# Gate weights of a mixture-of-experts stage: spread over partitions by a round trip through memory in place of matmuls with ones, with a new order of the work

**Trace summary.** One profiled execution on the slowest core, in us unless ns is written; L12 is line 12 of the kernel. 1 busy time (PEld: TensorE's weight loads), 2 busy tenths in 40 slices (PEclk: granted clock), 3 DMA queues, 4 the chain that ended last, 5 costly groups with the idle time before them and its releaser, 6 DMA issues.

```text
span 1846.0 us, 42505 instructions
## 1 busy us (share of the span) xinstructions
PE 1728.5 (94%) x13900; PEld 1265.8 (69%) x13900; DVE 1440.3 (78%) x4940; ACT 1306.4 (71%) x3834; POOL 966.0 (52%) x978
## 2 busy tenths in 40 slices
PE   3799999999999999999979999999999999999976
PEld 3466666666666677667645777777777777777755
DVE  6476776776776776776756899999999999999973
ACT  0477777776776766776746788888888888888862
POOL 3445544534544544544314566666666666666642
PEclk8799999999999999999989999999999999999975
DMA  8266456456556555556220000000000000000000
GB/s 115 43 111 127 97 107 128 98 107 126 100 108 123 102 109 121 104 107 120 67 62 1 1 6 6 4 6 6 6 6 4 6 6 6 6 4 6 6 5 7
DMA packets 138777, 105.16 MB, mean 57 GB/s; under 512 B 45184, under 2 KB 125888, under 8 KB 138560
## 3 DMA queue, kind: packets, MB, share of 16 engines
q1 hardware_dynamic: 131376, 101.32, 28.2%
q10 hardware_dynamic: 7184, 1.14, 0.6%
HBM read 70.31 MB, written 32.11 MB: 55 GB/s over the span
## 4 chain that ended last, share of the span: by engine, by line
PE 59%; DVE 23%; ACT 8%; issue 6%; ACTq 1%; DMA 1%; POOL 1%; DVEq 0%; POOLq 0%; SPq 0%
PE bank L596 42%; PE bank L758 11%; DVE st L1413 4%; PE bank L780 3%; DVE prob_t L1429 3%; DVE prob_t L1644 2%; DVE mv L1417 2%; PE bank L710 2%; ACT L1214 2%; ACT hid L1192 2%; DVE n L1429 2%; DVE ctx_sb L1306 2%; DVE prob L1554 1%; ACTq L1090 1%; DVE x_parts L1306 1%
## 5 line engine op out<-in xcount | busy, mean ns | idle before, releaser
L1108 ACT ACTIVATE prob<-bank,nmax 98x196 f32<-98x196 f32 x1024 | 421.4, 434 | 62.2 <-DVE nmax L1444 60.7
L499 POOL COPY hid<-x_sb 64x1568 f32<-64x1568 f32 x128 | 393.4, 3074 | 115.1 <-DVE y_a L1429 80.8
L1444 DVE TENSOR_REDUCE nmax<-bank 98x2 f32<-98x392 f32 x512 | 264.3, 557 | 99.7 <-PE bank L596 99.6
L1192 ACT ACTIVATE hid<-bank,b_c 128x392 f32<-128x392 f32 x512 | 274.3, 583 | 65.7 <-PE bank L596 63.1
L758 PEld LDWEIGHTS bank<-ident,prob 98*98 98x98 f32 x2048 | 178.9, 128 | 70.2 <-issue 35.8
L758 PE MATMUL bank<-ident,prob 98*98 98x98 f32 x2048 | 222.5, 252 | 0.9 <-DVE prob_t L1455 0.6
L1108 ACT ACTIVATION_READ_ACCUMULATOR prob<-bank,nmax 98x1 f32 x1024 | 222.6, 217 | 0.0
L596 PE MATMUL bank<-x_a,g_sb 64*98 64x196 f32 x2048 | 216.7, 340 | 6.1 <-ACT prob L1108 2.6
L596 PEld LDWEIGHTS bank<-x_a,g_sb 64*98 64x98 f32 x2048 | 159.6, 163 | 69.3 <-issue 54.7
L596 PE MATMUL bank<-x_parts,w_hi 128*128 128x392 f32 x512 | 194.1, 379 | 0.5 <-ACT hid L1192 0.3
L596 PE MATMUL bank<-prob_t,v_tok 98*64 98x392 f32 x1024 | 192.4, 496 | 0.7 <-DVE ctx_sb L1306 0.7
(11 more groups left out here) (242 smaller groups left out, 3787.3 us busy)
## 6 DMA issues: line engine op xcount, KB each, us to landing
x_sb<-in_x_dram SPq DMA_DIRECT2D x192, 196.0 KB, 5.8
ctx_scratch<-ctx_sb SPq DMA_DIRECT2D x128, 196.0 KB
ctx_r<-ctx_scratch SPq DMA_DIRECT2D x64, 392.0 KB, 4.4
v_scratch<-v_lin SPq DMA_DIRECT2D x32, 98.0 KB, 2.1
v_tok<-v_scratch SPq DMA_DIRECT2D x64, 49.0 KB
out_dram<-ctx_sb SPq DMA_DIRECT2D x64, 49.0 KB
hid<-in_L_ffn_W_dram SPq DMA_DIRECT2D x1, 512.0 KB
hid<-in_L_ffn_W_dram ACTq DMA_DIRECT2D x1, 512.0 KB
```

The source lines that it names most:

```text
L499: nc.gpsimd.tensor_copy(dst, src[:, :, :, HALF_PX * half:HALF_PX * (half + 1)])\
L1108: last = nc.scalar.activation(prob[c][0:CH, n * TOK:(n + 1) * TOK], bank[b][0:CH, i * TOK:(i + 1) * TOK], ACT.Exp, bias=nmax[c][:, n:n + 1 ...
L1192: nc.scalar.activation(hid[:, ep % 2, q % 4, :], bank[q % 2][:, 0:PAIR], ACT.Relu, bias=b1_c[:, q:q + 1]).then_inc(S["relu_done"], 1)
L1444: V.tensor_reduce(nmax[c][:, n:n + 3:2], bank[slot_banks("q", j, s // 2)[k % 2]][0:CH, 0:PAIR].rearrange("p (n t) -> p n t", n=2), AX_X, A ...
```

**Timings so far.**

| | before |
|---|---|
| time, median of 3 | 1850.86 us (1848.2 to 1854.36) |
| time of the profiled execution | 1847.7 us |
| its span in the trace | 1846.0 us |
| TensorE matmul busy | 1728.5 us (94%) |
| VectorE busy | 1440.3 us (78%) |
| ScalarE busy | 1306.4 us (71%) |
| GpSimd busy | 966.0 us (52%) |

**Task.**

```python
h = tok(x)                                             # (64, 196, 64)
h = h + attn0(layernorm(h))                            # 8 heads
x = layernorm(h)                                       # the block of the change:
gate_scores = einsum('bsd,ed->bse', x, Wg) + bg        # 8 experts
topk_scores, topk_idx = top_k(gate_scores, 2)
topk_probs = softmax(topk_scores)
combine = sum(topk_probs[..., None] * one_hot(topk_idx, 8), axis=-2)
for e in range(8):
    y = relu(x @ W1[e].T + b1[e]) @ W2[e].T + b2[e]    # hidden 256
    out = out + combine[..., e:e + 1] * y
h = h + out
h = h + attn1(layernorm(h))                            # linear attention, then an MLP with gelu
h = h + ffn1(layernorm(h))                             # routed: the 97 best tokens of 196
```

**Change tried.** The four matmuls of `spread_gate` and the four copies of `store_gate` go. The gate weights are no longer split into a rounded part and a rest. After the turn, eight rows (one an expert) of 392 float32 values are copied by ScalarE, and SyncE's queue writes them to memory (`write_comb`, 12.5 KB) and reads them back with two transfers, each of which puts four of the rows on 64 partitions (`spread_comb`). They land in `g_sb`, two buffers that the first stage used and the second stage before did not. `weigh` waits for both transfers instead of for the copies. The store of the output shares that queue, in a list of three steps. The lists of all engines are reordered: on VectorE `weigh` 0 and 1 move from the end of a pass to the start of the next, while `k_max`, `q_shift` and `lo_l2` move from the start to the end of the pass ahead; TensorE's and ScalarE's lists are turned likewise, and on GpSimd `sum_experts` moves down. The matrix `pick_r` is no longer made. The diff, cut:

```diff
+        comb_dram = nc.dram_tensor("comb_scratch", (NP, EXPERTS, PAIR), F32, kind="Internal").ap()
...
-        comb_t = sb("comb_t", [128, PAIR], F32R)
-
-        comb_b = prob[0][:, :].rearrange("p (q t) -> p q t", q=EP)
+        comb_t = sb("comb_t", [EXPERTS, PAIR])
+
...
-            for j in range(0, NP):
+            def write_comb(j):
+                wait_apart(sp, S["sp_waits"], S["comb_stored"], j + 1)
+                sp.dma_start(comb_dram[j], comb_t[:, :]).then_inc(S["comb_kept"], 16)
+
+            def spread_comb(j):
+
+                sp.wait_ge(S["comb_kept"], 16 * (j + 1))
+                if j < 2:
+                    sp.wait_ge(S["scores_ready"], 16 * NP)
+                else:
+                    sp.wait_ge(S["prod_done"], EP * (j - 1))
+                for r in range(2):
+                    src = comb_dram[j].rearrange("(q r) t -> r q t", r=2)[r].partition_broadcast(C)
+                    sp.dma_start(g_sb[j % 2][r * C:(r + 1) * C, :, :], src).then_inc(comb_ld[j % 2], 16)
+
+            def store_out(j):
                 sp.wait_ge(S["l3_fin"], j + 1)
                 for c in range(2):
                     dst = out.rearrange("(j m) (c p) d -> j c p m d", m=2, c=2)[j, c]
                     sp.dma_start(dst, o_sb[:, 2 * c:2 * c + 2, :]).then_inc(S["l3_stored"], 16)
+
+            def body2(i, live):
+
+                def at(lag, step, *args):
+                    if live(lag):
+                        step(i - lag, *args)
+
+                at(6, store_out)
+                at(1, spread_comb)
+                at(0, write_comb)
+
+            run_lagged(sp, NP, DEPTH, body2)
             sp.wait_ge(S["l3_stored"], 32 * NP)
...
-                at(3, sum_experts, 1)
-                at(3, sum_experts, 2)
-                at(3, sum_experts, 3)
+                at(4, base_attn)
                 at(1, rstd_pow, "m")
                 at(6, base_ffn)
                 at(3, rstd_pow, "3")
                 at(3, norm_apply, "3")
+                at(5, rstd_pow, "6")
                 at(3, rstd_pow, "4")
                 at(4, rstd_pow, "5")
-                at(5, rstd_pow, "6")
+                at(1, norm_apply, "m")
                 at(4, base_mlp)
-                at(1, norm_apply, "m")
+                at(2, sum_experts, 1)
                 at(6, route)
+                at(2, sum_experts, 2)
+                at(2, sum_experts, 3)
                 at(6, finish_pair)
-                at(3, base_attn)
...
-            def spread_gate(j, ep):
-
-                if ep == 0:
-                    pe.wait_ge(S["comb_stored"], j + 1)
-                else:
-                    pe.wait_ge(S["cb_stored"], EP * j + ep)
-                mm(bank[4][:, 0:PAIR], pick_r[:, ep, :], comb_t[:, :]).then_inc(S["cb_ready"], 1)
...
             def turn_xm(j):
-                at_least(pe, S["cb_stored"], EP * j)
+                at_least(pe, S["comb_stored"], j)
                 turn_norm(flat(y_m), bank[4], "ln_m", j, "xm_t")
...
+                at(2, ff1, 6)
+                at(1, turn_xm)
+                at(3, l1_q)
                 at(6, l3_out)
-                at(1, turn_xm)
                 at(2, ff1, 7)
+                at(4, l2_in, 0)
                 at(5, turn_l3)
-                at(4, l2_in, 0)
                 at(2, ff2, 2)
                 at(2, ff2, 3)
                 at(3, l1_kt)
+                at(5, l3_w)
                 at(1, gate_mm)
-                at(5, l3_w)
                 at(4, l2_in, 1)
                 at(1, ff1, 0)
+                at(5, l3_wi)
+                at(3, l1_g)
                 at(2, moe_out)
-                at(3, l1_g)
-                at(5, l3_wi)
                 at(4, l2_out)
                 at(1, ff1, 1)
                 at(3, l1_qm)
                 at(1, ff1, 2)
                 at(1, turn_gate)
-                at(5, l3_in, 0)
                 at(3, l1_mt)
                 at(1, ff1, 3)
-                at(1, spread_gate, 0)
+                at(5, l3_in, 0)
                 at(3, l1_attn)
                 at(1, ff1, 4)
-                at(1, spread_gate, 1)
                 at(1, ff2, 0)
                 at(1, ff2, 1)
-                at(1, spread_gate, 2)
                 at(2, turn_l1)
                 at(1, ff1, 5)
                 at(5, l3_in, 1)
                 at(3, turn_l2)
                 at(2, l1_k)
-                at(1, spread_gate, 3)
-                at(1, ff1, 6)
-                at(2, l1_q)
...
             def store_comb(j):
                 act.wait_ge(S["comb_ready"], j + 1)
-                at_least(act, S["cb_ready"], EP * j)
-                nc.scalar.activation(comb_t[:, :], bank[4][:, 0:PAIR], ACT.Copy).then_inc(S["comb_stored"], 1)
-
-            def store_gate(j, ep):
-                act.wait_ge(S["cb_ready"], EP * j + ep + 1)
-                at_least(act, S["prod_done"], EP * (j - 1) + ep + 1)
-                nc.scalar.activation(comb_b[:, ep, :], bank[4][:, 0:PAIR], ACT.Copy).then_inc(S["cb_stored"], 1)
+                at_least(act, S["comb_kept"], 16 * j)
+                nc.scalar.activation(comb_t[:, :], bank[4][0:EXPERTS, 0:PAIR], ACT.Copy).then_inc(S["comb_stored"], 1)
...
-                at(3, hi_l2)
-                at(1, store_gate, 3)
+                at(1, relu, 8)
+                at(1, relu, 9)
+                at(2, hi_l1)
+                at(1, relu, 10)
+                at(1, relu, 11)
+                at(5, l3_gelu, 1)
+                at(2, k_bias_add)
                 at(1, relu, 12)
                 at(1, relu, 13)
+                at(3, hi_l2)
                 at(2, k_exp)
+                at(2, q_exp)
                 at(1, relu, 14)
-                at(2, q_exp)
+                at(0, hi_xm)
                 at(1, relu, 15)
                 at(4, hi_l3)
-                at(0, hi_xm)
                 at(3, l2_gelu, 0)
                 at(4, router_bias)
                 at(3, l2_gelu, 1)
                 at(0, store_comb)
                 at(0, relu, 6)
                 at(0, relu, 7)
-                at(0, store_gate, 0)
                 at(4, l3_gelu, 0)
-                at(0, store_gate, 1)
-                at(0, relu, 8)
-                at(0, relu, 9)
-                at(0, store_gate, 2)
-                at(1, hi_l1)
-                at(0, relu, 10)
-                at(0, relu, 11)
-                at(4, l3_gelu, 1)
-                at(1, k_bias_add)
...
             def weigh(j, ep):
 
                 dve.wait_ge(S["ff2_ready"], EP * j + ep + 1)
-                dve.wait_ge(S["cb_stored"], EP * j + ep + 1)
                 if ep == 0:
+                    dve.wait_ge(comb_ld[j % 2], 32 * (j // 2 + 1))
                     at_least(dve, S["moe_ready"], j)
                 V.scalar_tensor_tensor(out=prod[:, ep, :], in0=bank[2 + ep % 2][:, 0:PAIR], scalar=b2_c[:, ep:ep + 1],
-                                       in1=comb_b[:, ep, :], op0=ALU.add, op1=ALU.mult).then_inc(S["prod_done"], 1)
+                                       in1=g_sb[j % 2][:, ep, :], op0=ALU.add, op1=ALU.mult).then_inc(S["prod_done"], 1)
...
                 L.link(V.reciprocal(gmax[:, :], gsum[:, :]))
-                L.link(tt(comb[:, :, :], gexp[:, :, :], gmax[:, :].unsqueeze(2).to_broadcast([CH, G, EXPERTS]),
+                at_least(dve, S["comb_ready"], j)
+                L.mark(tt(comb2[:, :, 0:EXPERTS], gexp[:, :, :], gmax[:, :].unsqueeze(2).to_broadcast([CH, G, EXPERTS]),
                           ALU.mult))
-                at_least(dve, S["comb_ready"], j)
-                L.link(V.tensor_copy(comb2[:, :, 0:EXPERTS].bitcast(F32R), comb[:, :, :]))
-                L.mark(tt(comb2[:, :, 32:32 + EXPERTS], comb[:, :, :], comb2[:, :, 0:EXPERTS], ALU.subtract))
                 L.end()
...
-                at(3, k_max)
-                at(3, q_shift)
+                at(6, add_b2)
+                at(2, weigh, 0)
+                at(2, weigh, 1)
+                at(3, q_norm)
                 at(6, select_tokens)
-                at(6, add_b2)
-                at(4, lo_l2)
-                at(0, norm_stats, "m")
-                at(3, q_norm)
-                at(2, weigh, 2)
                 at(1, lo_xm)
                 at(5, lo_l3)
+                at(2, weigh, 2)
+                at(0, norm_stats, "m")
                 at(2, weigh, 3)
                 at(3, store_k_t)
                 at(3, k_norm)
                 at(1, gate_scores)
                 at(2, add_experts)
+                at(5, store_w_i)
                 at(3, store_kx)
                 at(2, norm_stats, "3")
-                at(5, store_w_i)
                 at(1, gate_weights)
                 at(4, add_h4)
                 at(3, store_qm)
                 at(3, add_fx)
                 at(3, norm_stats, "5")
                 at(2, norm_apply, "4")
-                at(5, rank_tokens)
+                at(4, norm_apply, "6")
                 at(3, norm_apply, "5")
                 at(2, lo_l1)
-                at(1, weigh, 0)
-                at(1, weigh, 1)
```

(30 more changed lines are left out.)

**After the run.** Change in run time: +3.2%.

The changed kernel took 1909.39 us (1902.56 to 1917.98, four runs) beside 1849.66 us for the kernel before (four runs too): a ratio of 1.0317, with a 95% interval of 1.0299 to 1.0335. It is slower by 60 us, where about 30 us less were forecast. The profiled execution had a span of 1916.2 us; executions of this kernel differ by more than those of before, and their mean granted clock differs with them, from 0.931 in the one of 1917.98 us to 0.941 in the one of 1902.56 us.

What follows compares the result with a forecast made beforehand. The prediction took TensorE and VectorE together to bound the second stage, and VectorE alone after the change. About 1.0 us x 33 passes = 33 us off 1850.9 us gave 1820 us, range 1800 to 1846.

Steps and rivals of the forecast that it cites:

- The new order should cost nothing: Second stage: the reordered lists put the first two weighings after the transfers, at no cost.
- two bounding engines: Second stage: TensorE, 24.6 us, and VectorE, 24.3 us, of a 25.7 us pair bound it together; ScalarE has room.
- The full clock: Second stage: the steady stretch that the prediction's busy times came from ran at full clock.
- The gain of 30 us: Whole kernel: predicted to take 1820 us, from 1850.9 us; faster 0.83.
- VectorE's work was said to fall from 24.3 to 23.5 us a pass: Second stage: VectorE loses 0.8 us of work a pair and keeps 1.4 us of gaps.
- The 0.8 us of the cast and the subtraction: VectorE, each pair: the removed cast of 0.18 us and subtraction of 0.61 us.
- TensorE was said to fall from 24.6 to 23.1 us a pass: Second stage: four matmuls with ones removed for each pair, 4 x 0.377 = 1.5 us of TensorE.
- VectorE bounds the pair alone: Second stage: after the change VectorE alone sets the pair, at 24.7 to 24.9 us.
- the forecast of 33 us from the saved work: Second stage: about 1.0 us saved in each of 33 passes, less than 2% of 1850.9 us.
- about 11 us of the 14 that VectorE had left: Gate weights to first weighing: a write of 2.1 us and two reads of 4.4 us fit within VectorE's other work.
- The rival that was named for the other side: Spread transfers queued behind the output store land 2 to 3 us late; pair about 27 us, kernel 1890 us; slower 0.10.
- ScalarE's saving lay off the path: Second stage: four ScalarE copies removed for each pair, 4 x 0.489 = 2.0 us, off the path.

Runs made afterwards that it cites:

- the fastest variant: The changed kernel with the routed block's norm application moved back on VectorE and GpSimd's steps reordered as well; 1837.96 us, ratio 0.9937 to the kernel before.

**Why the prediction was wrong.**

**The main cause.** The loss is the new order on VectorE, through TensorE's clock. The list applied the routed block's layer norm ahead of that of the MLP, for which TensorE waits, so that TensorE stood idle 2.0 us a pass in place of 0.9. After 17 of 22 such waits in the steady stretch its granted clock fell from 2.4 to 1.2 GHz, for 3.4 to 10.2 us (a mean of 0.92 of full speed, before 1.00). With that one step moved back and all else as changed, the kernel took 1847.6 us in place of 1909.4, at a full clock. With the step left and eight matmuls put in the gap whose result nothing reads, it took 1860.9 us: the low clock is 48 of the 60 us.

**"The new order should cost nothing" was the step that failed.** The prediction looked only at what the order does to the transfers, their landing ahead of the first weighing. It took two bounding engines at about 95% each and did not ask which wait on each would grow. The row was there before: TensorE waited 0.9 us a pass for exactly this norm application. The diff showed two norm applications changing places ahead of it.

**The full clock was taken as given.** The sum used durations at 2.4 GHz. In a kernel whose TensorE is busy 95% of the time, one idle stretch a pass was enough to lose it. Such an oscillation is told in the Trainium skill, "TensorE: Matmul & The Clock Gate", section "HAM oscillation — how this bites in real kernels": there the engine waits some 3 to 5 us for a transfer each time, its clock falls, and the next stretch starts cold. The trace agrees in kind, with shorter waits: 0.50 from 1442 to 1452 us, right after a wait of 1.97 us. It does not follow each such wait: 26 us earlier one of 2.16 us left the clock at 1.00. Why it fell at some waits and not at others is not shown.

**The gain of 30 us would not have come either.** With the step moved back the clock was full and the wait 0.9 us, and the kernel took 1847.6 us against 1849.9 before (the kernel before, measured again beside each set of variants, took 1849.9 and 1849.4 us). Two terms of the sum were mis-sized.

**VectorE's work was said to fall from 24.3 to 23.5 us a pass; it rose from 24.2 to 24.7.** The 0.8 us of the cast and the subtraction did go. In return, operations that read and write the on-chip memory grew beside GpSimd's: the eight norm applications from 473 to 590 ns, 0.9 us a pass, the two of the gate scores from 460 and 425 to 803 and 698 ns, 0.6 us. The transfers do not do this: cut from 64 to 2 partitions, they left the norm applications at 590 ns. GpSimd does. A norm application took 332 to 353 ns, but 636 to 883 ns where a GpSimd operation of 256 elements ran beside it for more than half of its time, and that was so for 20 of 80 before and for 45 of 72 after. In the kernel with the one step moved back, the gate scores' two took 996 and 832 ns; with GpSimd's steps reordered as well, so that its power operation and not its additions of 256 elements ran beside them, they took 430 and 425 ns, and the kernel 1838.0 us in place of 1847.6. The Trainium skill, "GPSIMD Engine Reference", section "8. Key points", says that the two engines share their interfaces to the on-chip memory and contend when VectorE's instruction has two inputs there or runs in a two-port mode. The trace agrees for the two-input ones; in which mode the norm applications run, no run shows.

**TensorE was said to fall from 24.6 to 23.1 us a pass, so that VectorE bounds the pair alone; it stayed at 24.3 to 24.5.** The sum took the 0.377 us of each removed matmul as time saved. But with the step moved back, at a full clock, TensorE's busy time was 24.5 us a pass, and 24.3 in the fastest variant, 96% of its pass of 25.4. Why so little came back is not shown, nor how much of that busy time is needed: with eight extra matmuls in the gap the others filled 23.8 us. In the fastest variant VectorE's work was 23.7 us, close to the forecast, and the pass took 25.4 in place of the 24.7 to 24.9 forecast, so VectorE did not bound it alone. The engines still wait for each other in it: TensorE is idle for 0.9 us ahead of the turn in each pass, VectorE for 0.4 us for GpSimd's reciprocal root.

**The saved work was worth less than forecast even with mended lists.** With the new method in the old order VectorE's work fell to 23.9 us and TensorE had four matmuls fewer, and yet the kernel took 1857.8 us against 1849.9 before: TensorE waited longer, 1.3 us in place of 0.9, its clock fell at 3 of 23 waits, and VectorE waited for a transfer in 5 of 23 passes. So the forecast of 33 us from the saved work was at best a gain of 11.5 us (1838.0 against 1849.4), and only with two lists mended.

**The transfers were judged right in their effect, and too slow in their size.** They were to take about 11 us of the 14 that VectorE had left. From the end of `store_comb` at 1406.9 us to the landing of the second transfer at 1414.7 us it was about 8, the first weighing came at 1419.9, and no weighing waited for one. The rival that was named for the other side, transfers landing 2 to 3 us late, did not come about; the time of 1909 us came from something else. That ScalarE's saving lay off the path fits the trace: it was busy 39 us less, and the kernel was no faster.

**What to carry to other kernels.**

When two engines are busy 95% each, look at the one wait a pass that is left on TensorE before the order is changed, and see that whatever releases it comes first on the other engine; here a microsecond more of it halved the clock for 3 to 10 us in most passes. Taking work from an engine moves its other operations to stand beside other neighbours: compare the mean durations of operations that the change does not touch. Do not book a matmul's duration as time saved: four of 0.377 us a pass were taken out here, and in the two kernels with the step moved back TensorE's busy time fell by 0.1 and 0.3 us. And test an order apart from a method: here moving one step was worth 62 us, while the method in the old order lost 8 us and with both lists mended gained 11.5.

**What the runs showed of the hardware that was not expected.**

- The clock fell at 17 of 22 waits of 1.9 to 2.2 us and at 3 of 23 waits of 1.3 us, and stayed low for 3.4 to 10.2 us; from 1442 to 1452 us TensorE was busy throughout. With waits of 0.9 us it never fell in the steady stretch.
- Useless work can pay: eight matmuls whose result nothing reads, executed as 16 in 1.91 us a pass, made the changed kernel 48 us faster.
- A subtraction of 256 elements with two inputs in the on-chip memory took 996 ns beside GpSimd's additions of 256 elements, and 430 ns beside its operations of 4 elements.
- A transfer of 392 KB that repeats four rows on 64 partitions landed in 5.4 us while another ran beside it; VectorE's norm applications took 590 ns with it, and as long with a transfer to two partitions.
- With four matmuls of 377 ns each taken out of every pass, TensorE's busy time was 0.1 and 0.3 us a pass below the kernel before, in two kernels at a full clock.
